# The mask of the transposed attention scores, added by VectorE in PSUM instead of by TensorE's identity products

## What was changed

The identity products of `scores_t` are gone. VectorE adds the mask bias to the scores of a head in their three PSUM banks, in one instruction, and ScalarE's exponential waits for a new semaphore that this instruction raises. On VectorE it stands behind the unit of a head's first slot and before the unit of its second slot and the first maximum. ScalarE, which makes the bias of a later row in the same buffer, waits for that semaphore too.

```diff
@@ mask_bias_t (ScalarE)
-                        act.wait_ge(st_ready, b.index * H)
+                        act.wait_ge(masked, (b.index - 1) * H)
                     nc.scalar.activation(maskT_b[:, b.parity, :, :], maskT8[:, :, :], ACT.Copy, scale=MASKED,
@@ exponentials (ScalarE)
-                act.wait_ge(st_ready, H + hd + 1)
+                if masks:
+                    act.wait_ge(masked, hd + 1)
+                else:
+                    act.wait_ge(st_ready, H + hd + 1)
@@ VectorE
+            def mask_scores(b, h):
+
+                if h == 0:
+                    dve.wait_ge(mask_ready, b.index * 2 + 2)
+                hd = b.index * H + h
+                dve.wait_ge(st_ready, H + hd + 1)
+                scores = st[0:MC, :, 0:2 * S]
+                nc.vector.tensor_tensor(scores, scores, maskT_b[:, b.parity, :, :].rearrange(
+                    "p (k j) s -> p k (j s)", k=3), ALU.add).then_inc(masked, 1)
@@ quarter (VectorE)
-                    for k in (0, 1):
-                        for unit in slots[4 * j + k]:
-                            unit_step(unit)
+                    for unit in slots[4 * j]:
+                        unit_step(unit)
+                    if masks and b.exists():
+                        mask_scores(b, h)
+                    for unit in slots[4 * j + 1]:
+                        unit_step(unit)
                     if (b + 1).exists():
                         maximum(b + 1, h, 0)
@@ scores_t (TensorE)
-                if masks and h == 0:
-                    pe.wait_ge(mask_ready, b.index * 2 + 2)
                 for j in range(NJ):
                     out = st[0:MC, j // 2, (j % 2) * S:(j % 2 + 1) * S]
-                    if masks:
-                        nc.tensor.matmul(out, ident_b[0:MC, 0:MC], maskT_b[:, b.parity, j, :], start=True,
-                                         stop=False)
                     for t, (at, rows, _) in enumerate(terms):
                         ins = nc.tensor.matmul(out, k_stack(b.parity, at(h), rows)[:, j * MC:(j + 1) * MC],
-                                               q_stack(b.parity, at(h), rows), start=(t == 0 and not masks),
+                                               q_stack(b.parity, at(h), rows), start=(t == 0),
                                                stop=(t == len(terms) - 1))
```

More of the change, by code:

```diff
@@ L308, in cross_attention @@
         if masks:
-            mask_in, maskT_in, mask_ready = sem("mask_in"), sem("maskT_in"), sem("mask_ready")
+            mask_in, maskT_in, mask_ready, masked = sem("mask_in"), sem("maskT_in"), sem("mask_ready"), sem("masked")
         N_ST_DMA = 6
```

## The computation

```python
q = (x @ Wq).reshape(B, N, H, D).transpose(0, 2, 1, 3)
kv = (context @ Wkv).reshape(B, M, 2, H, D).transpose(2, 0, 3, 1, 4)
k, v = (kv[0], kv[1])
attn = jnp.einsum('bhnd,bhmd->bhnm', q, k) * SCALE
attn = jnp.where(mask[:, None, :, :], attn, -jnp.inf)
attn = jax.nn.softmax(attn, axis=-1)
out = jnp.einsum('bhnm,bhmd->bhnd', attn, v)
out = out.transpose(0, 2, 1, 3).reshape(B, N, C)
return out @ Wo
# outside: x = x + jnp.tanh(g_xattn[1]) * attention(_layernorm(x), ctx_1024, mask, ...)
```

## The kernel as it stood

| what | value |
|---|---|
| median of 3 runs | 2143.3 us (2139.24 to 2150.29) |
| the profiled execution: its own time | 2140.95 us |
| its span | 2139.2 us |
| mean granted TensorE clock, of full speed | 0.939 |
| busy: TensorE | 1865.8 us (87%) |
| busy: VectorE | 1417.8 us (66%) |
| busy: GpSimd | 1199.1 us (56%) |
| busy: ScalarE | 1008.8 us (47%) |

### One profiled run, no edit

How to read it: one execution, slowest core, us unless ns; L and a number is a source line. 1 busy time by engine, 2 the same in 40 slices (tenths; PEclk the granted TensorE clock), 3 DMA queues, 4 the chain that set the end, 5 groups by cost and what they waited for, 6 DMA issues and landing times. The chain is left out here.

```text
span 2139.2 us, 41319 instructions
## 1 busy us (share of the span) xinstructions
PE 1865.8 (87%) x14714; PEld 1301.2 (61%) x14742; DVE 1417.8 (66%) x2585; ACT 1008.8 (47%) x1311; POOL 1199.1 (56%) x1462
## 2 busy tenths in 40 slices
PE   5799999999997469897598999999999967989995
PEld 3477777777766357786256676676767753444442
DVE  4767777776765467876354666666766456888863
ACT  3167766766768586655223434434434441111110
POOL 3166766766765342434213766766766323777763
PEclk9899999999996679999798999999999988999997
DMA  7445445454430511111542444544444421333222
GB/s 205 110 107 137 117 117 132 114 130 122 113 80 19 184 26 44 34 43 35 179 122 74 137 131 131 150 132 139 146 133 120 158 80 30 67 81 76 70 67 65
DMA packets 238668, 222.43 MB, mean 104 GB/s; under 512 B 116137, under 2 KB 200361, under 8 KB 237993
## 3 DMA queue, kind: packets, MB, share of 16 engines
q1 hardware_dynamic: 238504, 220.22, 37.5%
HBM read 138.61 MB, written 67.53 MB: 96 GB/s over the span
## 5 line engine op out<-in xcount | busy, mean ns | idle before, releaser
L709 POOL TENSOR_TENSOR a_p_hl<-a_p,a_p_hl 125x448 bf16<-125x448 f32 x540 | 564.6, 1047 | 448.0 <-ACT a_p_hl L846 419.2
L836 ACT ACTIVATE a_p<-a_psum 125x1344 f32<-125x1344 f32 x192 | 247.9, 1291 | 135.6 <-PE a_psum L1248 128.5
L1014 DVE TENSOR_REDUCE a_nm<-a_psum 112x1 f32<-112x750 f32 x256 | 237.4, 934 | 98.7 <-PE a_psum L1268 97.6
L846 ACT ACTIVATE a_p_hl<-a_p 125x1344 bf16<-125x1344 f32 x192 | 254.0, 1323 | 82.6 <-PE a_psum L1286 79.1
L1286 PEld LDWEIGHTS a_psum<-a_v_st,a_p_hl 125*128 125x128 bf16 x4608 | 176.7, 98 | 39.6 <-issue 18.5
L1286 PE MATMUL a_psum<-a_v_st,a_p_hl 125*128 125x65 bf16 (+2 forms) x4608 | 188.2, 194 | 10.9 <-POOL a_p_hl L709 4.3
L1158 PE MATMUL a_psum<-a_chl,a_w 128*128 128x375 bf16 x768 | 143.0, 332 | 20.6 <-DVE a_w L905 14.9
L1158 PE MATMUL a_psum<-a_chl,kept_w 128*128 128x375 bf16 x768 | 136.3, 330 | 24.1 <-DVE kept_w L905 17.9
L1268 PE MATMUL a_psum<-a_k_st,a_q_st 96*112 96x375 bf16 x512 | 127.4, 334 | 25.7 <-DVE a_nm L1014 19.1
L1158 PE MATMUL a_psum<-a_w,a_chl 128*125 128x512 bf16 x576 | 140.3, 386 | 9.1 <-DVE a_m_parts L995 5.7
L814 ACT ACTIVATE a_v_st<-a_psum 125x512 bf16<-125x512 f32 x96 | 58.3, 608 | 190.0 <-PE a_psum L1158 190.0
(11 more groups left out here) (251 smaller groups left out, 3851.4 us busy)
## 6 DMA issues: line engine op xcount, KB each, us to landing
a_k<-a_k_tmp SPq DMA_DIRECT2D x64, 375.0 KB, 2.9
a_k_st<-a_k SPq DMA_DIRECT2D x96, 187.5 KB, 3.4
kept_k<-a_k SPq DMA_DIRECT2D x96, 187.5 KB, 3.3
a_c<-in_ctx_t SPq DMA_DIRECT2D x16, 750.0 KB, 6.0
ctx_parts<-a_chl SPq DMA_DIRECT2D x16, 750.0 KB, 9.2
a_chl<-ctx_parts SPq DMA_DIRECT2D x16, 750.0 KB, 6.5
a_q_st<-a_q SPq DMA_DIRECT2D x192, 56.0 KB, 2.2
rounded<-a_fw SPq DMA_DIRECT2D x24, 352.0 KB, 3.7
```

Of the source, the lines that this page charges most:

```text
L709: ins = nc.gpsimd.tensor_tensor(p_hl[0:MC, h % 2, 1, cols], p32[0:MC, h % 2, cols], p_hl[0:MC, h % 2, 0, cols], ALU.subtract)
L836: nc.scalar.activation(p32[0:MC, par, :].rearrange("p (b n) -> p b n", b=3), st[0:MC, :, 0:2 * S], ACT.Exp, scale=scale).then_inc(exp_done, 1)
L846: nc.scalar.activation(p_hl[0:MC, par, 0, :], p32[0:MC, par, :], ACT.Copy).then_inc(phi_done, 1)
L1014: ins = nc.vector.tensor_reduce(out, sm_[0:HALF, 0:2, 0:MK], AX.XY, ALU.max, negate=True)
```

## Expected

The prediction took TensorE as the bound in the second attention, with VectorE nearly full. Relief of 33 us, 8 us for the last row and 5 us of new waits gave -33 + 8 + 5 = -20, so 2123 us, range 2100 to 2155.

## Measured

Run time went up by 1.1%.

The changed kernel took 2166.23 us (median of 4 runs, 2162.25 to 2173.54), against 2141.27 us of the kernel before. The ratio is 1.0108, 95% interval 1.008 to 1.0136: slower by about 25 us.

A forecast was written before the change was run, and what follows sets the result against it.

The forecast's parts named there:

- The relief, taken as 33 us: TensorE, first seven rows: dropping six identity products per head returns 56 x 0.59 = 33 us, all in the bound stretch.
- The price of one head: Second attention, TensorE: one identity product costs about 0.1 us, so a head's six cost 0.59 us.
- Busy for 49.80 of 50 us: Middle of the second attention: TensorE sets the pace, busy 48.55 and 49.80 of 50 us at granted clock 1.00.
- New waits of TensorE, taken as 5 us: ScalarE now stands behind VectorE, so units behind the exponential get banks back later: an estimated 5 us of TensorE waits.
- that was covered: Exponential waits about 1.6 us more for the addition; covered, as it started at 1411.78, next head's score products at 1421.75.
- the way to the other side: VectorE, 94% full and served in order, cannot absorb waits; banks and maxima late, near 2174 us; slower by over 0.5%: 0.20.
- Nearly full, but not the bound: In 50 us of about 5.3 heads, VectorE goes from 36.0 to 44.3 us of work; TensorE would need 46.9.
- The last row, taken as 8 us: No other work covers the chain of score products, addition, exponential: 1.56 - 0.59 = 1.0 us per head, 8 us over 8.
- its 1 us per head: In the way to the other side: each head takes 1 us more than it saves; formula 2143 + 56 x (1.0 - 0.59) + 8.

## Afterwards

### Why the prediction was wrong

The forecast was 2123 us, 20 us faster; the kernel took 2166 us, 25 us slower. The main cause is the addition's 1.56 us on VectorE, served in VectorE's fixed order. Against a kernel with neither the identity products nor the addition (2126.3 us) it costs 38 to 40 us. Cut to 0.18 us in the same place, with every wait kept, the kernel took 2133.5 us, so 33 us hang on the duration of the work. The 7 us that remain for the hand-over are not clear of the scatter of the executions. TensorE's relief, which was to pay for the addition, is worth 13 us.

In what follows rows 0 to 6 are the seven batch rows beside whose heads the next row's maxima, projections and transposes run; the last row has its eight heads alone.

- **The relief, taken as 33 us (56 heads x 0.59 us).** This step failed. The price of one head was right, but the forecast let all of it through, and TensorE had little lead over the next limit. With the products gone and nothing put in their place the kernel gained 13 us. In rows 0 to 6 of that kernel's profile TensorE's idle time rose by 14 us (13.9 to 28.1). Of this, 7 us are waits for the pieces of the next row's K, which need 7.8 us from VectorE's last write through two DMA transfers to TensorE. Its busy time fell by 26 us instead of 33, at a slightly lower granted clock (0.98 against 0.99). "Busy for 49.80 of 50 us" said that TensorE was the bound, not by how much.
- **New waits of TensorE, taken as 5 us.** This step failed most. The forecast looked at one thing that depends on the addition, the next head's score products, and that was covered: between 1200 and 1680 us they never wait for the exponential. It named the banks that come back late and put 5 us on them without a row. The thing behind the addition in VectorE's own list, the maximum of the next row's first half, it did not price at all; it stood only in the way to the other side. TensorE needs this maximum before it can make the second half of the next row's scores in the same banks. Before the change it did so 1.6 us after the maximum had ended (median of 56 heads), in 24 heads less than 1.56 us after it; now the maximum comes up to 2.9 us later. Waits for it went from nothing to 14.9 us in that stretch, and rows 0 to 6 take 17.4 us more than without the addition (570.9 against 553.5 us). With the products kept as well, the waits are 13.9 us and the whole addition costs 36 us, so it is not TensorE's faster pace that brings them out. That the work costs this much is shown by the runs; that it does so through the maxima is read from the waits, as no run took that path away alone.
- **"Nearly full, but not the bound".** True as said, though the count behind it was a little high: 56 heads in 565 us are 5.0 in 50 us, not 5.3. VectorE was at 76% in rows 0 to 6. What the traces show is a loss of order and latency more than of throughput. The path goes twice between VectorE and ScalarE: addition, exponential, ScalarE's part of a projection or transpose, VectorE's part of it, maximum. In one head followed in the changed kernel's timeline, VectorE was idle for 1.74 us while the scores for the maximum lay ready. With the addition put behind the maximum, and ScalarE's part of the projection ahead of the exponential, the waits for the maxima fell to 3.0 us, waits for the units' banks and K took their place, and the kernel took 2215.9 us; that run moved the lists of two engines at once and so does not settle how much is order. The Trainium skill says of ScalarE's and VectorE's queues that they are strict FIFO ("TensorE: Matmul & The Clock Gate", section "Architectural detail"), and the timelines here agree: no maximum passes the addition, or the piece of work behind it, though its input is there (ready at 1477.20, started at 1480.70 us).
- **The last row, taken as 8 us.** The mechanism was right, the term too small: 11.6 us in the profiles, and about 12 us when that row alone was put back (2153.6 us). The forecast counted 1.56 - 0.59 us per head, and plain heads show it: the first two exponentials of the row start 4.4 us apart where it was 3.4. It left out that in two heads the addition also stands behind the low bf16 part of the exponentials that VectorE makes (1.56 us) and starts 1.85 and 1.6 us late. It also left out that TensorE's longer idle times came with a lower clock, 0.83 against 0.90 in the first 46 us of the row; a second profile of the kernel before had 1.00 there, so the clock's share is not firm.
- **The sum.** It was -33 + 8 + 5 = -20. Measured, the relief is -13 in all, the addition +38 to +40, and of the net 25 us about half falls in the last row. The forecast's way to the other side had the right mechanism, VectorE served in order and maxima that come late, and its 2174 us are nearly the right size. But it was tied to VectorE being full, which it was not; its 1 us per head was a guess, called the net loss in words and counted as the gross one in the formula; and it got a chance of 1 in 5. That its size came near is luck in part: it let the relief through in full.

What stays open: how much of the relief's shortfall is the lower clock and how much the DMA, which no run separates; how much of the loss in rows 0 to 6 goes through the maxima; and whether some other order of ScalarE's and VectorE's lists would hide the addition. Only one was tried.

### What to carry to other kernels

When work moves to an engine that is 65% busy, its share of busy time says little. Write down what stands behind the new instruction in that engine's list and in the list of whoever waits for it, and compare each item's slack with the instruction's duration. Here 1.56 us met maxima whose slack had a median of 1.6 us and was smaller than 1.56 us in 24 of 56 heads. And before counting a bound engine's saved time in full, look for the wait that is already there in small (K pieces, 3.9 us before): here it grew as the engine came sooner (11.3 us) and kept a good part of the gain.

### What the runs showed of the hardware

Two things had not been expected. Taking 33 us of products from seven rows lowered the mean granted clock from 0.99 to 0.98. Apart from the first heads, the lower level (half speed, 1.2 GHz) was granted in five stretches of 3.4 us each, after idle gaps of TensorE of 1.4 to 2.6 us; the kernel before had one such stretch there in each of its two profiles. And two executions of the same kernel came to the same point of the same code at 1086.0 and 1090.6 us, so a difference of some microseconds between two profiles has to be placed in time before it is explained.
